# A graph layer's edge pass: the store in seven parts, new shares of the gathered rows, and one-row fetches by SyncE

### Which function is being tuned?

```python
def _egnn_conv(x, src, dst, edge_attr, W_msg, W_edge, W_root, b):
    msg = x[src] @ W_msg + edge_attr @ W_edge
    agg = jax.ops.segment_max(msg, dst, num_segments=x.shape[0])
    agg = jnp.where(jnp.isneginf(agg), 0.0, agg)
    return agg + x @ W_root + b
...
h = jnp.maximum(_layernorm(x, axis=-1), 0.0)
c1 = jax.nn.leaky_relu(_egnn_conv(h, src, dst, edge_attr, W1_msg, W1_edge, W1_root, b1))
c2 = jax.nn.leaky_relu(_egnn_conv(c1, src, dst, edge_attr, W2_msg, W2_edge, W2_root, b2))
return x + c2
```

### Which lines change?

The chunk is stored in seven parts (six of four columns, one of one), each behind the columns it holds. The shares of columns follow two lists of six chunks. VectorE copies 160 and 224 rows a chunk (144 and 208 before); ScalarE has what is left of the picked columns. In every sixth chunk from the ninth on, one column less is gathered by GpSimd: SyncE loads its 128 node numbers on one partition and issues one transfer of one row for each, in six parts of 24 or 16, one part a round, behind its other transfers. TensorE adds that column from its own buffer.

```diff
-POOL_COLUMNS = [[22], [22, 21]]
-DVE_ROWS = [144, 208]
+POOL_COLUMNS = [[22, 22, 22, 22, 22, 21], [21, 21, 22, 21, 22, 21]]
+DVE_ROWS = [160, 224]
+LIFTED_FROM, LIFTED_EACH = 8, 6
...
+LIFT_PARTS, LIFT_PARTS_LAST = [0, 24, 48, 72, 96, 112, P], LIFTED_EACH - 1
...
+        src_columns = src.rearrange("(p k t) -> k t p", p=P, t=T)
...
+        lift_ids = sb("lift_ids", [1, 2, P], I32)
+        lift_rows = sb("lift_rows", [P, 2, D])
...
-                s.tg = [shares[k % len(shares)] for k in range(CHUNKS - BARE)] + [T] * BARE
-                s.dve_from = [(tg - FROM) * P for tg in s.tg]
+                s.lifts = {k: n for n, k in enumerate(range(LIFTED_FROM, CHUNKS - BARE, LIFTED_EACH))}
+                s.tg = [shares[k % len(shares)] - (k in s.lifts) for k in range(CHUNKS - BARE)] + [T] * BARE
+                s.picks_from = [tg + (k in s.lifts) for k, tg in enumerate(s.tg)]
+                s.dve_from = [(first - FROM) * P for first in s.picks_from]
...
-            def edge_store(ph, k, first=0, last=T):
-                c = k % RING
-                sp.wait_ge(ph.columns, T * k + last)
-                sp.dma_start(run_chunks[:, k, first * D:last * D], run[:, c, first * D:last * D]
-                             ).then_inc(ph.stored[c], 16)
+            def edge_store(ph, k):
+
+                for t, n in QUADS:
+                    sp.wait_ge(ph.columns, T * k + t + n)
+                    sp.dma_start(run_chunks[:, k, t * D:(t + n) * D], run[:, k % RING, t * D:(t + n) * D]
+                                 ).then_inc(ph.stored[k % RING], 16)
+
+            lift_registers = [sp.alloc_register(f"lifted{n}") for n in range(LOADED)]
+
+            def lift_ids_load(ph, k):
+
+                n = ph.lifts[k]
+                wait_slot(sp, ph.lifted[n % 2], 16 * P * (n // 2))
+                with nc.allow_non_contiguous_dma(reason="one column of src on one partition"):
+                    sp.dma_start(lift_ids[:, n % 2, :], src_columns[k:k + 1, ph.tg[k], :]).then_inc(ph.lift_ids_loaded[n % 2], 16)
+
+            def lift(ph, table, k, part):
+
+                n = ph.lifts[k]
+                if part == 0:
+                    sp.wait_ge(ph.lift_ids_loaded[n % 2], 16 * (n // 2 + 1))
+                    wait_slot(sp, ph.msg_ready, NQ * (k - 2 * LIFTED_EACH + 1))
+                for at in range(LIFT_PARTS[part], LIFT_PARTS[part + 1], LOADED):
+                    sp.load(lift_registers, lift_ids[0:1, n % 2, at:at + LOADED])
+                    for p in range(at, at + LOADED):
+                        node = sp.snap(lift_registers[p - at], min_val=0, max_val=N - 1)
+                        sp.dma_start(lift_rows[p:p + 1, n % 2, :], table[bass.ds(node, 1), :]
+                                     ).then_inc(ph.lifted[n % 2], 16)
+                if part == LIFT_PARTS_LAST and k + LIFTED_EACH in ph.lifts:
+                    lift_ids_load(ph, k + LIFTED_EACH)
...
                 for k in range(RING, CHUNKS):
                     ids_loads(ph, k)
                     attr_loads(ph, k)
                     edge_store(ph, k - RING)
                     pen_loads(ph, k)
-                for k in range(CHUNKS - RING, LAST):
+                    for part in range(LIFTED_EACH):
+                        if k + 5 - part in ph.lifts:
+                            lift(ph, table, k + 5 - part, part)
+                for k in range(CHUNKS - RING, CHUNKS):
                     edge_store(ph, k)
-
-                edge_store(ph, LAST, 0, TAIL)
-                edge_store(ph, LAST, TAIL, T)
...
                         for u in range(max(t, tg), t + n):
-                            if u == tg:
+                            if k in ph.lifts and u < ph.picks_from[k]:
+                                b = ph.lifts[k] % 2
+                                pe.wait_ge(ph.lifted[b], 16 * P * (ph.lifts[k] // 2 + 1))
+                                mm = pe.matmul(to[:, (u - t) * D:(u - t + 1) * D], ident[:, :], lift_rows[:, b, :],
+                                               start=False, stop=(u == t + n - 1))
+                                continue
+                            if u == ph.picks_from[k]:
                                 pe.wait_ge(ph.picked_by_dve, k + 1)
```

More of the change, by code:

```diff
@@ L73 @@
 NQ = len(QUADS)
-TAIL = T - 5
+LIFT_PARTS, LIFT_PARTS_LAST = [0, 24, 48, 72, 96, 112, P], LIFTED_EACH - 1
 HOT_PARTS = [(0, 9), (9, 17), (17, 25)]
@@ L250, in __init__ @@
                 shares = POOL_COLUMNS[layer]
-                s.tg = [shares[k % len(shares)] for k in range(CHUNKS - BARE)] + [T] * BARE
-                s.dve_from = [(tg - FROM) * P for tg in s.tg]
+                s.lifts = {k: n for n, k in enumerate(range(LIFTED_FROM, CHUNKS - BARE, LIFTED_EACH))}
+                s.tg = [shares[k % len(shares)] - (k in s.lifts) for k in range(CHUNKS - BARE)] + [T] * BARE
+                s.picks_from = [tg + (k in s.lifts) for k, tg in enumerate(s.tg)]
+                s.dve_from = [(first - FROM) * P for first in s.picks_from]
+                assert all(tg >= FROM for tg in s.tg)
                 s.act_from = [first + DVE_ROWS[layer] for first in s.dve_from]
+                s.lifted, s.lift_ids_loaded = sems(name + "_lifted", 2), sems(name + "_lift_ids_loaded", 2)
                 s.attr_loaded, s.ids_loaded = sems(name + "_attr_loaded", RING), sems(name + "_ids_loaded", RING)
@@ L357, in pen_loads, with edge_pass @@
                 sp.dma_start(pen[:, k % RING, :], penalty[:, T * k:T * (k + 1)]).then_inc(ph.pen_loaded[k % RING], 16)
-            def edge_store(ph, k, first=0, last=T):
-                c = k % RING
-                sp.wait_ge(ph.columns, T * k + last)
-                sp.dma_start(run_chunks[:, k, first * D:last * D], run[:, c, first * D:last * D]
-                             ).then_inc(ph.stored[c], 16)
-            def edge_pass(ph):
+            def edge_store(ph, k):
[22 more added lines that the diff above has]
+                    lift_ids_load(ph, k + LIFTED_EACH)
+            def edge_pass(ph, table, tables_stored):
                 for k in range(RING):
@@ L371, in edge_pass @@
                     pen_loads(ph, k)
+                for b in range(NR):
+                    sp.wait_ge(tables_stored[b], 16 * NSTEPS)
+                lift_ids_load(ph, LIFTED_FROM)
                 for k in range(RING, CHUNKS):
@@ L401, in _ @@
                 ids_loads(edges[0], k)
-            edge_pass(edges[0])
+            edge_pass(edges[0], msg_table[0], norm.stored)
             for k in range(RING):
                 ids_loads(edges[1], k)
-            edge_pass(edges[1])
+            edge_pass(edges[1], msg_table[1], mid.stored)
             for b in range(NR):
@@ L461, in mend_seams @@
                 for c in range(RING):
-                    pool.wait_ge(ph.stored[c], 16 * (len(range(c, CHUNKS, RING)) + (c == LAST % RING)))
+                    pool.wait_ge(ph.stored[c], 16 * NQ * len(range(c, CHUNKS, RING)))
                 pool.wait_ge(zero_stored, 32)
@@ L1021, in step @@
                     dve.wait_ge(ph.pen_loaded[c], 16 * (k // RING + 1))
-                    wait_slot(dve, ph.stored[c], 16 * (k // RING))
+                    wait_slot(dve, ph.stored[c], 16 * NQ * (k // RING))
                     if parts:
```

### What does the profiler show before the change?

The page is one execution under the profiler, slowest core; times in us unless marked ns, Lnnn a source line. Parts: engine busy times, 40 slices in busy tenths (PEclk is TensorE's granted clock), DMA queues, the critical chain, the costliest instruction groups (busy, mean ns, idle before and its releaser), DMA issues. The chain is left out here.

```text
span 7215.2 us, 159841 instructions
## 1 busy us (share of the span) xinstructions
PE 4286.0 (59%) x13988; PEld 2786.3 (39%) x13988; DVE 5533.9 (77%) x50892; ACT 6060.2 (84%) x59868; POOL 5386.0 (75%) x5705
## 2 busy tenths in 40 slices
PE   5666656666656665665665555556565555555554
PEld 4444444444444443444453333333333333333333
DVE  6888888888888888888547777777777777777773
ACT  5989998888888888888259899889889999998970
POOL 5777777777777777777677777777777777777776
PEclk9666666666666666666656666666666666666665
DMA  3343333333333433333333333333333343333333
GB/s 112 99 106 103 103 98 106 96 106 101 101 103 98 105 97 105 100 102 104 88 75 98 106 104 98 105 106 99 103 105 103 99 106 104 98 105 106 98 108 101
DMA packets 469372, 732.86 MB, mean 102 GB/s; under 512 B 300624, under 2 KB 313508, under 8 KB 436244
## 3 DMA queue, kind: packets, MB, share of 16 engines
q0 software_dynamic: 180960, 278.32, 18.6%
q1 hardware_dynamic: 277528, 426.43, 18.4%
q10 hardware_dynamic: 9756, 17.95, 0.8%
HBM read 397.01 MB, written 322.05 MB: 100 GB/s over the span
## 5 line engine op out<-in xcount | busy, mean ns | idle before, releaser
L454 POOL DMA_INDIRECT rows<-msg_table,ids x5451 | 5155.4, 946 | 1689.9 <-issue 1671.0
L290 ACT COPY pick_t<-feat_t 96x1 f32 x58976 | 5774.8, 187 | 663.7 <-issue 618.7
L290 DVE COPY pick_t<-feat_t 96x1 f32 x43296 | 3125.9, 141 | 1039.7 <-issue 666.6
L606 PE MATMUL bank<-w_blocks,attr_t 128*128 128x384 f32 (+1 forms) x3500 | 1933.0, 645 | 2739.9 <-DVE run L1039 2021.4
L606 PEld LDWEIGHTS bank<-w_blocks,attr_t 128*128 128x128 f32 (+1 forms) x3500 | 797.4, 258 | 3558.0 <-DVE run L1039 1997.8
L1039 DVE SCALAR_TENSOR_TENSOR run<-run,pen,bank 128x96 f32<-128x96 f32 x6250 | 1893.7, 303 | 307.5 <-PE bank L609 231.6
L609 PE MATMUL bank<-rows,ident 128*128 128x384 f32 (+1 forms) x3008 | 1482.4, 583 | 0.0
L609 PEld LDWEIGHTS bank<-rows,ident 128*128 128x128 f32 x3008 | 756.4, 252 | 618.4 <-issue 396.1
L992 DVE TENSOR_TENSOR hot<-iota_bank,node_p 128x1125 bf16<-128x1125 f32 x375 | 462.5, 1233 | 0.4
L616 PE MATMUL bank<-w_msg,pick_t 96*128 96x96 f32 x1598 | 419.8, 398 | 0.0
L996 DVE TENSOR_TENSOR hot<-iota_bank,node_j 128x900 bf16<-128x900 f32 x375 | 379.9, 1013 | 0.0
(11 more groups left out here) (97 smaller groups left out, 831.1 us busy)
## 6 DMA issues: line engine op xcount, KB each, us to landing
run_rows<-run SPq DMA_DIRECT2D x248, 1200.0 KB
attr<-in_edge_attr SPq DMA_DIRECT2D x250, 400.0 KB
rows<-msg_table,ids POOLq DMA_INDIRECT x5451, 2.5
msg_table<-msg_out ACTq DMA_DIRECT2D x40, 234.4 KB
out<-msg_out ACTq DMA_DIRECT2D x20, 234.4 KB
rows<-in_x SPq DMA_DIRECT2D x20, 210.0 KB
msg_out<-in_x SPq DMA_DIRECT2D x20, 210.0 KB
ids<-in_src SPq DMA_DIRECT2D x250, 12.5 KB
```

The costliest lines, as they stand in the source:

```text
L290: ins = copy(pick_t[:, c, at + n:at + n + 1], feat_bytes[:, bass.ds(address - feat_at, 4)].bitcast(F32))
L454: pool.indirect_dma_start(out=rows[:, c, t * D:(t + 1) * D], out_offset=None, in_=table, in_offset=bass.IndirectOffsetOnAxis(ap=ids[:, c, ...
L606: pe.matmul(to, attr_t[0:n * DE, c, g * P:(g + 1) * P], w_blocks[layer][0:n * DE, 0:n * D], start=True, stop=False)
```

### How fast was the old version?

| what | value |
|---|---|
| time, median of 3 runs | 7220.33 us (7219.34 to 7220.56) |
| the profiled execution: its own time, its span | 7216.9 us, 7215.2 us |
| GpSimd busy | 5386.0 us (75%) |
| ScalarE busy | 6060.2 us (84%) |
| VectorE busy | 5533.9 us (77%) |
| TensorE busy | 4286.0 us (59%) |
| SyncE's queue, waiting for the running maximum before a store | 5206.3 us in 250 times |
| stretch 300 to 3300 us (first edge pass): gathers | 2404 in 3000 us |
| stretch 3900 to 6900 us (second edge pass): gathers | 2404 in 3000 us |

### What was expected?

GpSimd was taken to bound both edge passes at 1.26 us a gather. Its 81 fewer gathers were worth 102 us; counting on four fifths of that gave 7140 us, range 7108 to 7250 us.

### What happened to the run time?

The kernel now needs 3.9% more time.

The changed kernel takes 7500.99 us (7495.53 to 7505.34) against 7220.44 us for the kernel before (medians of four runs each): a ratio of 1.0388, 95% interval 1.037 to 1.0406. It is slower, by 281 us.

A forecast was written before the change was run, and what follows sets the result against it.

The forecast's parts named there:

- GpSimd bounds the kernel before: Both edge passes: GpSimd gathers one column after another at 1.26 us each and waits for hardly anything else.
- Taking 81 gathers from it is worth 102 us: GpSimd, 40 columns fewer in the first pass and 41 in the second: 102 us, if nothing else becomes the bound.
- VectorE's 16 rows cost 1.2 us a round: VectorE copies 16 rows more a chunk at 0.072 us each, 1.2 us; in the second pass it has no slack.
- The seven-part store wins back what VectorE and ScalarE lack: Parts of at most 192 KB hold up fetches less, winning back 1.6 us (VectorE) and 0.9 us (ScalarE) from issue idle.
- 24 one-row transfers take SyncE about 12 us, which fits: SyncE between two stores: about 0.5 us a transfer, 12 us for 24, within some 20 us of waiting.
- a fifth of 102 us: Allowance for losses over the whole kernel: only four fifths of the 102 us from GpSimd's 81 gathers were counted on.
- a slower ending, some 7400 us: Both passes: added copies lengthen 123 rounds each, some 210 us in all; chance of slower 0.28.
- the gaps stay as they are: Condition for ending slower: long gaps behind the 1.2 MB store, 2.12 us on ScalarE and 1.62 us on VectorE, remain.
- the two that the prediction left open: Gaps behind the chunk's store, amid copies, read as instruction or operand fetches held up by its packets.

### Why was the prediction wrong?

The prediction was 7140 us, faster; the measured time is 7500.99 us, 281 us slower than before.

- **GpSimd bounds the kernel before.** Right: with the store in seven parts and nothing else changed the time stayed at 7217.07 us, and GpSimd waited for TensorE for 2.4 us in 2000 of the second pass.
- **Taking 81 gathers from it is worth 102 us.** Right only as long as nothing else is the bound: moving just the 40 columns to SyncE gave 44 us of the 50 they are worth. In the changed kernel GpSimd's gain ended as waiting.
- **VectorE's 16 rows cost 1.2 us a round.** Mis-sized for the second pass. The prediction took only busy time, 16 x 0.072 us. With nothing but the new shares the round of the second pass grew by 1.74 us, from 26.91 to 28.65 us: the two added batches of eight copies make two more columns that hold two batches, and 0.30 us of idle stands ahead of each second batch. In the first pass, with 18 and then 20 batches on 25 columns, none doubled, the round stayed at 27.46 us; VectorE had waited there for TensorE for 110.2 us in 2000 before.
- **The seven-part store wins back what VectorE and ScalarE lack, in the second pass 1.6 and 0.9 us a round.** This is the step that failed, on VectorE in the second pass. That the store holds VectorE up was read rightly, but in parts it holds it up again and again: a gap of about 0.43 us behind two parts in three, most ending 1.2 to 1.9 us after their issue, in place of two long ones a round. With only the store in parts VectorE's issue waits (idle time for which the profile shows no releaser) in the second pass fell from 310.3 to 267.5 us in 2000, 0.6 us a round. Added to the new shares, the parts shortened that pass's round by only 0.22 us (28.65 to 28.43 us). In the first pass the step held: with the new shares and one store a chunk TensorE waited for ScalarE's rows for 330.0 us in 2000, with the parts added it did not, and from its first to its last running maximum that pass took 3370.3 us, 28 us less than before, about the 25 us that 20 gathers are worth.
- **24 one-row transfers take SyncE about 12 us, which fits.** The size was right, 11.59 us, but the next loads came late: GpSimd waited for node numbers for 128.8 us in 2000 of the second pass. That parts of the store would bunch behind the transfers was named, and priced, with all other losses, at a fifth of 102 us. It costs 153 us: new shares and the store in parts took 7347.79 us, with the transfers in a row added 7500.99 us.

The main cause of the slower time is that VectorE, which had no slack in the second pass, became the engine that the others wait for, and its round was lengthened in two ways of about the same size. The first is its added copies: the new shares with the store in parts took 7347.79 us, 131 us more than the store in parts with the old shares; with one store a chunk the new shares took 7395.41 us, 176 us more than before, and VectorE waited for TensorE for 1.0 us in 2000 of the second pass. The second is the place of the transfers, 153 us: put in groups of eight between the parts of the store, they left the kernel at 7313.94 us, 187 us below the changed kernel, while VectorE's long gaps in the second pass fell from 56.6 to 16.2 us in 1000 and in the first from 46.9 to 11.4 us. With one store a chunk the same transfers in a row cost nothing beside the shares (7398.97 us); what they harm is the spreading of the store. The store in parts and the transfers were not run together without the new shares.

The prediction named a slower ending, some 7400 us, for the case that the gaps stay as they are. The run that answers to it, the new shares with one store a chunk, took 7395.41 us, but that it came so near is in part luck: the sum had 1.2 us a round in the second pass and 0.5 us in the first, and the runs show 1.74 us and none.

What the gaps are can be read from VectorE's loads of eight addresses from SBUF into registers, one ahead of each batch of copies. Around the two gaps behind the 1.2 MB store of 5021.47 us in the kernel before (1.09 us at 5023.47 and 1.62 us at 5025.66 us) three such loads are (count, shortest/median/longest in ns, start):

```profile
L282 DVEq TENSOR_LOAD <-picks x1: 597/597/597, 5021.3 to 5021.3; - x1
L282 DVEq TENSOR_LOAD <-picks x1: 1339/1339/1339, 5022.1 to 5022.1; - x1
L282 DVEq TENSOR_LOAD <-picks x1: 1912/1912/1912, 5023.7 to 5023.7; - x1
```

From 4500 to 6500 us the median of the 1932 loads is 0.593 us. VectorE has 145 issue gaps of 0.75 us and more there: each ends 1.8 to 4.4 us after the issue of a store, and each stands right behind a load that took 1.07 to 2.01 us. So it is the load of operands that is held up, of the two that the prediction left open, and not an instruction fetch: all 145 gaps stand ahead of the first of eight copies, none within a batch. With the store in parts the longest load is 1.40 us, but 551 of 1937 take 0.6 us and more, against 269 before; the mean fell only from 0.670 to 0.656 us, and in the changed kernel it is 0.673 us.

By what path the store delays these loads is open. The Trainium skill, in "DMA: Bandwidth & Descriptors", section "Queues, rings and completion order", says that a DMA engine goes round its queues and changes only at a packet's end. That would let a large store delay a transfer of another queue; the gaps behind each part agree in time (most end 1.2 to 1.9 us after the issue), but no run here shows that a register load goes through such a queue.

### What carries over to other kernels?

Where three engines run without waits, moving work off the bound one only helps if the engine that receives it has slack in its own timeline; price what it receives with the idle around it, as the timeline shows it for the place where it will stand, not by busy time. Here that idle was the load of addresses ahead of each batch of copies. Cutting up a transfer that holds others up also cuts up the hold-up: count what one part costs before taking the whole as won. And on a queue issued in order, a run of small transfers delays what stands behind it: put between the parts of a store, 24 one-row transfers cost nothing that was seen (7313.94 us against 7347.79 us without them), in a row they took back the 48 us that the parts had gained and 105 us more.

### What did the runs show of the hardware?

- VectorE's load of eight addresses from SBUF into registers takes 0.593 us (median of 1932). Where two batches of copies stand in one column, 0.30 us of it shows as idle time of the engine.
- After a 1.2 MB store issued by SyncE, VectorE's register loads took up to 2.0 us and left gaps of 0.8 to 1.8 us, though the profile shows no semaphore between the two there. After a 192 KB part the gaps were about 0.43 us, and 35 of 38 ended 1.2 to 1.9 us after its issue.
- SyncE issues a one-row transfer from a register's address in 0.41 us in a group of eight, behind their one load of addresses (3.25 us), and in 0.48 us when 24 stand in a row with two such loads among them (11.59 us).
- In the second pass before, ScalarE, VectorE and GpSimd kept the same pace with almost no waiting for one another; their busy shares of the whole kernel, 84%, 77% and 75%, did not tell which had slack. Each run with the new shares, which load VectorE more, showed it in the second pass, with rounds of 28.30 us and more.
